# Attention scores from two rounded four-byte parts on two row groups instead of three bfloat16 parts on four column groups

**Profile.** How to read it: one execution, slowest core, us unless ns; L and a number is a source line. 1 busy time by engine, 2 the same in 40 slices (tenths; PEclk the granted TensorE clock), 3 DMA queues, 4 the chain that set the end, 5 groups by cost and what they waited for, 6 DMA issues and landing times.

```text
span 488.4 us, 10543 instructions
## 1 busy us (share of the span) xinstructions
PE 457.2 (94%) x4249; PEld 229.2 (47%) x4249; DVE 197.8 (41%) x753; ACT 319.1 (65%) x418; POOL 155.1 (32%) x182
## 2 busy tenths in 40 slices
PE   6989999999999999999999988689999999999983
PEld 4432333334343343433343334347777777776531
DVE  5740310015562136530565756503343433433346
ACT  2739999999999999899999983313333323322314
POOL 4100000000103711027213736421656666666500
PEclk9989999999999999999999997899999999999997
DMA  4277869930000100001000117033654656610183
GB/s 112 64 163 161 183 148 333 368 125 2 1 1 23 53 18 1 1 14 53 24 2 16 36 42 241 5 87 108 182 158 142 192 167 187 177 41 20 28 331 86
DMA packets 51403, 50.01 MB, mean 102 GB/s; under 512 B 7415, under 2 KB 43519, under 8 KB 51354
## 3 DMA queue, kind: packets, MB, share of 16 engines
q1 hardware_dynamic: 46746, 43.22, 31.3%
q0 software_dynamic: 4608, 6.11, 3.9%
HBM read 29.64 MB, written 22.82 MB: 107 GB/s over the span
## 4 chain that ended last, share of the span: by engine, by line
PE 83%; DVE 6%; ACT 5%; issue 2%; DMA 2%; POOL 1%; SPq 0%; ACTq 0%; POOLq 0%; DVEq 0%
PE banks L751 22%; PE banks L765 21%; PE banks L938 15%; PE banks L957 8%; ACT probs L588 3%; PE banks L891 3%; PE banks L700 2%; PE banks L925 2%; PE banks L778 2%; PE banks L795 1%; POOL slots_dram L486 1%; PE banks L817 1%; PE banks L686 1%; PE banks L986 1%; DVE stats L1414 1%
## 5 line engine op out<-in xcount | busy, mean ns | idle before, releaser
L588 ACT ACTIVATE probs<-banks 128x1024 f32<-128x1024 f32 x256 | 239.6, 1075 | 17.9 <-PE banks L751 17.6
L751 PE MATMUL banks<-region,kst 75*32 75x512 bf16 x2048 | 137.7, 380 | 1.5 <-ACT probs L588 1.5
L765 PE MATMUL banks<-probs,vals 128*32 128x512 f32 x1024 | 132.9, 594 | 0.5 <-ACT probs L588 0.5
L495 POOL DMA_INDIRECT routed_dram<-region x80 | 78.2, 977 | 61.4 <-DVE region L1392 41.6
L751 PEld LDWEIGHTS banks<-region,kst 75*32 75x32 bf16 x2048 | 48.4, 95 | 101.6 <-issue 50.9
L486 POOL DMA_INDIRECT slots_dram<-rows,slot_u x64 | 62.7, 980 | 95.7 <-DVE slot_u L1291 77.7
L640 ACT ACTIVATE xnT<-banks 128x320 f32<-128x320 f32 x64 | 28.0, 437 | 81.1 <-PE banks L938 81.1
L938 PE MATMUL banks<-region 128*128 128x320 f32 x256 | 75.4, 437 | 1.8 <-ACT region L632 0.9
L938 PEld LDWEIGHTS banks<-region 128*128 128x128 f32 x256 | 45.8, 190 | 24.7 <-issue 9.2
L1381 DVE TENSOR_TENSOR region<-xnT,banks 128x320 f32<-128x320 f32 x64 | 31.2, 488 | 53.4 <-ACT xnT L640 53.4
L478 POOL COPY rows<-xf 128x512 f32<-128x512 f32 x14 | 8.0, 612 | 140.8 <-DVE xf L1209 139.4
(11 more groups left out here) (187 smaller groups left out, 368.1 us busy)
## 6 DMA issues: line engine op xcount, KB each, us to landing
slots_dram<-blank SPq DMA_DIRECT2D x16, 325.0 KB, 9.7
region<-slots_dram SPq DMA_DIRECT2D x32, 130.0 KB, 2.3
routed_dram<-zeros SPq DMA_DIRECT2D x16, 256.0 KB, 8.0
region<-L_ffn_wg_dram SPq DMA_DIRECT2D x16, 256.0 KB, 3.4
region<-L_ffn_wu_dram SPq DMA_DIRECT2D x16, 256.0 KB, 3.9
region<-L_ffn_wd_dram SPq DMA_DIRECT2D x16, 256.0 KB, 2.8
region<-qsplit SPq DMA_DIRECT2D x9, 384.0 KB
probs<-routed_dram SPq DMA_DIRECT2D x2, 1024.0 KB, 8.5
```

Source lines behind the costliest of these rows:

```text
L495: gp.indirect_dma_start(out=routed_dram[:, :], out_offset=bass.IndirectOffsetOnAxis(ap=yrow[:, k % XR, c:c + 1].bitcast(U32), axis=0), in_ ...
L588: sc.activation(probs[:, p % PBUFS, :], banks[:, s:s + 2, :].rearrange("p a n -> p (a n)"), ACT.Exp, scale=SCALE).then_inc(exp_done, 1)
L751: last = te.matmul(banks[cg * VW:(cg + 1) * VW, 2 * (p % SBUFS) + j, :].rearrange("p (h n) -> p h n", h=REP), kst[:, keys + cg * VW:keys + ...
L765: mm = te.matmul(banks[32 * g:32 * g + VW, PV_BANK, :], vals[:, g, (t // KT) * KT + kt, :], probs[:, (p - 1 + g // 2) % PBUFS, g % 2 * CH: ...
```

**Timings so far.**

| | before |
|---|---|
| median of three runs | 489.53 us |
| the profiled execution's own time | 490.11 us |
| its span in the profile | 488.4 us |
| TensorE busy | 457.2 us (94%) |
| ScalarE busy | 319.1 us (65%) |
| VectorE busy | 197.8 us (41%) |
| mean granted TensorE clock | 0.979 |
| exponentials, L588 | 256, first starts at 36.7 us, last at 288.3 us |
| score products, L751 | 2048, 137.7 us busy |
| products with the values, L765 | 1024, 132.9 us busy |

**Reference program.**

```python
q = (x @ Wq).reshape(B, T, 16, 8)
k = (x @ Wk).reshape(B, T, 4, 8)
v = (x @ Wv).reshape(B, T, 4, 8)
k = jnp.repeat(k, 4, axis=2); v = jnp.repeat(v, 4, axis=2)
scores = jnp.einsum('bqhd,bkhd->bhqk', q, k) * 8 ** -0.5
weights = jax.nn.softmax(scores, axis=-1)
out = jnp.einsum('bhqk,bkhd->bqhd', weights, v)
return out.reshape(B, T, 128) @ Wo
```

**Patch.** A part is now a four-byte value rounded to the float32r format, and there are two parts instead of three. A stack of one side has 32 rows of part products and 2 rows for the shift, 34 in all; heads 0 to 7 lie in rows 0 to 33 and heads 8 to 15 in rows 64 to 97. A pair's scores are two products of 128 keys by 512 queries, one on each half of the rows, into two banks. The stacks come back from DRAM as float32 (`qlanded`, `klanded`) and are copied into `qst` and `kst` with rounding: the keys of a chunk once, on ScalarE (chunk 0) and VectorE, the queries of each tile on VectorE into one of two buffers. GpSimd clears the rows of the shift. The general path becomes short loops, and one idle product stands before the first score in place of four.

```diff
-NPART = 3
+NPART = 2
+SIDE = 64
+ROWS = SIDE + STACK
+HALF = GROUPS // 2
+AHEAD = 2
...
-        kst = sb("kst", [STACK, CHUNKS * GROUPS * CH], BF16)
+        kst = sb("kst", [ROWS, CHUNKS * HALF * CH], F32R)
+        qst = sb("qst", [ROWS, AHEAD, HEADS // 2, P], F32R)
...
             def read_q(c, tokens, landed):
                 sp.wait_ge(q_stored[c], 16)
-                for a in range(NPART):
-                    sp.dma_start(qst[a * PROD:(a + 1) * PROD, :].rearrange("p (h n) -> p h n", h=HEADS)[:, :, tokens],
-                                 qsplit.rearrange("(h d) c n -> (d c) h n", d=HD)[:, :, tokens]).then_inc(landed, 16)
+                for side in range(2):
+                    for a in range(NPART):
+                        at = side * SIDE + a * PROD
+                        sp.dma_start(qlanded[at:at + PROD, :].rearrange("p (h n) -> p h n", n=TOK)[:, :, tokens],
+                                     qsplit[side * SIDE:(side + 1) * SIDE].rearrange("(h d) c n -> (d c) h n", d=HD)[:, :, tokens]).then_inc(landed, 16)
...
             def read_k(b):
                 sp.wait_ge(k_stored[b], 16 * NPART)
-                for a in range(NPART):
-                    sp.dma_start(kst[a * PROD:(a + 1) * PROD, 2 * b * GROUPS * CH:2 * (b + 1) * GROUPS * CH].rearrange("p (h n) -> p h n", n=CH),
-                                 ksplit[a, 2 * b:2 * b + 2].rearrange("c (h d) a n -> (d a) (c h) n", d=HD)).then_inc(k_stacked[b], 16)
+                if b:
+                    sp.wait_ge(k_rounded[0], 1)
+                    sp.wait_ge(k_rounded[1], 1)
+                for c in range(2):
+                    for side in range(2):
+                        for a in range(NPART):
+                            at = side * SIDE + a * PROD
+                            sp.dma_start(klanded[at:at + PROD, c * HALF * CH:(c + 1) * HALF * CH].rearrange("p (h n) -> p h n", n=CH),
+                                         ksplit[a, 2 * b + c, side * HALF * HD:(side + 1) * HALF * HD].rearrange("(h d) a n -> (d a) h n", d=HD)).then_inc(k_stacked[b], 16)
...
             def score_pair(p):
 
                 t, kt = p // SEG, p % SEG // 2
-                for j in range(2):
-                    g = 2 * (p % 2) + j
-                    keys = (t // KT) * (2 * GROUPS * CH) + (kt // CT * GROUPS + g) * CH + kt % CT * P
-                    asked = qst.rearrange("r (h n) -> r h n", n=TOK)[:, g * REP:(g + 1) * REP, t * P:(t + 1) * P]
-                    for cg in range(P // VW):
-                        last = te.matmul(banks[cg * VW:(cg + 1) * VW, 2 * (p % SBUFS) + j, :].rearrange("p (h n) -> p h n", h=REP),
-                                         kst[:, keys + cg * VW:keys + (cg + 1) * VW], asked, start=True, stop=True)
+                g = p % 2
+                if p % SEG == 0:
+                    pe.wait_ge(q_rounded, t + 1)
+                    if t % KT == 0:
+                        pe.wait_ge(k_rounded[t // KT * 2], 1)
+                if p % (KT * SEG) == SEG // 2:
+                    pe.wait_ge(k_rounded[t // KT * 2 + 1], 1)
+                keys = ((t // KT * 2 + kt // CT) * HALF + g) * CH + kt % CT * P
+                for side in range(2):
+                    rows_of = slice(side * SIDE, side * SIDE + STACK)
+                    last = te.matmul(banks[:, 2 * (p % SBUFS) + side, :].rearrange("p (h n) -> p h n", h=REP),
+                                     kst[rows_of, keys:keys + P], qst[rows_of, t % AHEAD, g * REP:(g + 1) * REP, :], start=True, stop=True)
                 last.then_inc(scores_ready, 1)
...
-            idle_products(4, xnT[:, 1, :], CH)
+            idle_products(1, xnT[:, 1, :], CH)
             pe.wait_ge(values_ready, 1)
-            pe.wait_ge(rows_set, 32)
-            pe.wait_ge(k_stacked[0], N_STACK)
-            pe.wait_ge(q_first, N_STACK)
...
+            def low_q(c):
 
                 dve.wait_ge(q_hi, c + 1)
-                if c >= 2:
-                    dve.wait_ge(q_split, c - 1)
-                ve.tensor_tensor(qrest[:, c % 2, :], banks[:, 2 + c, :], qparts[:, c % QBUFS, 0, :], ALU.subtract).then_inc(q_rest, 1)
+                ve.tensor_tensor(qparts[:, c % QBUFS, 1, :].bitcast(F32R), banks[:, 2 + c, :], qparts[:, c % QBUFS, 0, :], ALU.subtract).then_inc(q_split, 1)
...
-            def lo_q(c):
-
-                dve.wait_ge(q_mid, c + 1)
-                ve.tensor_tensor(qparts[:, c % QBUFS, 2, :], qrest[:, c % 2, :], qparts[:, c % QBUFS, 1, :], ALU.subtract).then_inc(q_split, 1)
...
+            def round_k(c, done):
+                dve.wait_ge(k_blank, 2)
+                dve.wait_ge(k_stacked[c // 2], K_STACK)
+                ve.tensor_copy(kst[:, c * HALF * CH:(c + 1) * HALF * CH], klanded[:, c % 2 * HALF * CH:(c % 2 + 1) * HALF * CH]).then_inc(done, 1)
+
+            def round_q(t, done=None):
+                dve.wait_ge(q_blank, 2 * (t + 1))
+                dve.wait_ge(q_stacked[t // CT] if t else q_first, Q_STACK)
+                if t >= AHEAD:
+                    dve.wait_ge(scores_ready, (t - AHEAD + 1) * SEG)
+                ve.tensor_copy(qst[:, t % AHEAD], qlanded.rearrange("r (h n) -> r h n", n=TOK)[:, :, t * P:(t + 1) * P]).then_inc(done or q_rounded, 1)
...
             def take(t):
 
                 dve.wait_ge(pv_ready, t + 1)
                 ve.tensor_copy(attT[:, t % CT, :], banks[:, PV_BANK, :]).then_inc(pv_taken, 1)
+                if t + AHEAD < TILES:
+                    round_q(t + AHEAD)
...
             take(2)
+            round_k(2, k_rounded[2])
+            round_k(3, k_rounded[3])
             divide(2)
...
+            round_q(13)
             divide(11)
             copy_back(2)
             norms(2)
             norms_again(2)
             divide(12)
+            round_q(14)
```

More of the change, by code:

```diff
@@ L9 @@
 U32 = mybir.dt.uint32
+F32R = mybir.dt.float32r
 ALU = mybir.AluOpType
@@ L77, in dram @@
             return nc.dram_tensor(name, shape, dt, kind="Internal").ap()
-        qsplit = dram("qsplit", [P, NPART, TOK], BF16)
-        ksplit = dram("ksplit", [NPART, CHUNKS, GROUPS * HD, NPART, CH], BF16)
-        shift_dram = dram("shift_dram", [NPART, HEADS * TOK], BF16)
+        qsplit = dram("qsplit", [P, NPART, TOK])
+        ksplit = dram("ksplit", [NPART, CHUNKS, GROUPS * HD, NPART, CH])
+        shift_dram = dram("shift_dram", [NPART, HEADS * TOK])
         slots_dram = dram("slots_dram", [E * CAP, ROW])
@@ L141, in build @@
         NM = HEADS * TILES
[L142 to L145, removed]
         probs = sb("probs", [P, PBUFS, 2 * CH])
+        rowmax = probs[:, 0, 0:NM]
+        shift_parts = probs[:, 1, 0:NPART * NM].rearrange("p (a n) -> p a n", a=NPART)
+        qchosen = probs[:, 3, 0:2 * P].rearrange("p (r n) -> p r n", r=2)
+        shiftT = probs[:, 2, 0:NPART * NM].rearrange("p (k a n) -> p k a n", a=NPART, n=P)
         attT = sb("attT", [P, CT, CH])
@@ L179, in build @@
         rows = sb("rows", [P, CT, TOPK, ROW])
+        klanded = rows[0:ROWS].rearrange("p t j w -> p (t j w)")[:, 0:2 * HALF * CH]
         blank = sb("blank", [P, SC, ROW])
@@ L210, in build @@
         vals_zero = sem("vals_zero")
-        rows_filled = sem("rows_filled")
-        rows_set = sem("rows_set")
+        zeros_ready = sem("zeros_ready")
+        k_blank = sem("k_blank")
+        q_blank = sem("q_blank")
         blank_ready = sem("blank_ready")
@@ L239, in build @@
         q_first = sem("q_first")
+        k_rounded = [sem(f"k_rounded{c}") for c in range(CHUNKS)]
+        k_rounded_early = sem("k_rounded_early")
+        q_rounded = sem("q_rounded")
+        q_shifted = sem("q_shifted")
+        q_chosen = [sem(f"q_chosen{r}") for r in range(2)]
         bound_ready = sem("bound_ready")
@@ L315, in build @@
         wd_v = wd.rearrange("e (c p) d -> p e c d", p=P)
-        N_STACK = 16 * NPART
+        Q_STACK = 16 * 2 * NPART
+        K_STACK = 16 * 2 * NPART * CHUNKS // BATCH
         @block.sync
@@ L331, in _ @@
             sp.dma_start(wo_s[:], Wo).then_inc(cent_loaded, 16)
[L332 to L335, removed]
             def write_q(c):
@@ L379, in _ @@
                 sp.wait_ge(shift_stored, 16 * NPART)
-                sp.wait_ge(rows_set, 32)
-                sp.dma_start(qst[SHIFT0:STACK, :], shift_dram[:, :]).then_inc(shift_stacked, 16)
+                sp.wait_ge(q_blank, 2 * TILES)
+                for side in range(2):
+                    sp.dma_start(qlanded[side * SIDE + SHIFT0:side * SIDE + STACK, :],
+                                 shift_dram[:, side * HEADS // 2 * TOK:(side + 1) * HEADS // 2 * TOK]).then_inc(shift_stacked, 16)
+            sp.wait_ge(zeros_ready, 1)
             sp.wait_ge(blank_ready, 2)
@@ L452, in _, with blank_q @@
             gp.memset(vals[:, :, :, HD:HD + 1], 1.0).then_inc(vals_zero, 1)
+            def blank_q(t):
+                for side in range(2):
+                    at = side * SIDE + SHIFT0
```

(124 more changed lines are left out.)

37 lines of the change are left out of this document (8 added, 29 removed).

**After the run.** Change in run time: -0.83%.

The changed kernel takes 484.44 us, the median of five executions (484.16 to 486.77), beside 489.29 us before, again of five (488.33 to 489.86). The ratio is 0.9917, with a 95% interval of 0.9889 to 0.9944. The medians differ by 4.85 us, and the ratio stands for 4.1 us (2.7 to 5.4): about half of the 8.5 us that were forecast.

What follows compares the result with a forecast made beforehand. ScalarE's exponentials were taken to bound the attention, with TensorE nearly level; 12 us won less 3.5 given back made about 8.5 us less, predicted 481.0 us, range 476.5 to 488.5.

Steps and rivals of the forecast that it cites:

- a later start and a slower clock: At the start of the attention: more transfers, a rounding copy and one idle product for four give back about 1.5 us.
- TensorE's need for two pairs: In the attention: scores of two pairs fall from 0.87 to about 0.43 us, so TensorE needs 1.3 of 1.84 us.
- the part behind the attention: After the last exponential: the tail and the expert stage were to stay as they are.
- About 14 us of the attention were lost to TensorE: In the attention: ScalarE's loss to TensorE, in waits and small gaps; 12 of the 14 us taken as won.
- waits on VectorE: Routing steps where TensorE waits on VectorE, 5.1 us before; a copy for each tile there gives back about 2 us.
- ScalarE's exponentials are the floor of the attention: In the attention: each exponential needs 0.921 us, two pairs 1.84 us, and 256 of them 235.8 us.
- The strongest way to a slower kernel: In the attention: rounded products cost what four-byte ones do, two pairs 2.58 us, about 580 us in all; slower 0.17.
- loads of weights that cannot hide: On TensorE in the attention: weight loads left uncovered would give some 500 us; slower as a whole 0.17.

**Why the forecast of 8.5 us was twice what came.**

The direction was right and the time lay inside the range that was given, but not by the way that was forecast: the attention, from the start of the first exponential to the end of the last, was to gain about 10 us and gained 1.3 (252.64 to 251.33). The 8.7 us that it fell short have two causes, and each is a mis-sized term of the sum: a half clock at its start (4.6 us, where 1.5 were put on a later start and a slower clock together), and TensorE's need for two pairs (1.66 us where 1.3 were forecast), to which the other 4.1 us are put down. That the kernel came out at about half of the forecast and not lower is luck: in the profiles the first exponential came 0.7 us earlier, where a later start was forecast, and the part behind the attention, which was to stay, was 1.3 us shorter.

**TensorE's need: changing the shape of the weights costs 0.33 us, there and back.** The forecast took the scores of two pairs from 0.87 to 0.43 us, and so TensorE's need for two pairs from 1.73 to 1.3 us, on the assumption that the rounded four-byte products stream like bfloat16 ones and that nothing else changes. It measured 1.66 us: 0.66 for the scores and 1.00 in place of 0.86 for the products with the values, which the change does not touch. Slow streaming is not the reason: where the first three pairs of scores follow each other with nothing between, at the full clock, the third begins 0.235 us after the second, so two pairs stream in 0.47 us. Nor did the products with the values become slower: in a kernel that does two groups of them in a row the two take 1.86 us, which is 2 x 0.86 and 0.14 once. What is left is 0.19 us in the scores and 0.14 with the values, 0.33 us, lost where one kind follows the other: 0.47 + 0.86 + 0.33 is the 1.66 found.

A tiny product of 4 columns with 32 columns of weights, put between the two score pairs, shows the same loss. In the changed kernel, whose score weights have 34 rows by 128 columns, it raised two pairs from 1.66 to 2.00 us, by 0.34. In the kernel before, where every score and every product with the values has 32 columns of weights, two pairs stayed at 1.72 us with it. There it started among scores on other columns of the array, so that a part of the 0.34 may be the loss of that; the 0.33 us above do not hang on it. That the shape costs without a change of type is seen in the kernel before: float32 products with the values (32 columns of weights) are followed by scores after 0.86 us, but by a float32 turn with 128 columns of weights after 0.96.

The Trainium skill, in "TensorEngine Tiling (Array Packing)", section "Tiling Modes", under "Key Properties", says that a change of tiling mode, unlike a mere change of tile, drains TensorE. The two runs with the tiny product agree: 0.34 us where the mode changes, nothing visible where it does not.

**What that was worth.** About 14 us of the attention were lost to TensorE before the change, and the forecast won 12 of them, less 2 for waits on VectorE, 10 in all. With the clock kept up, by four idle products ahead of the first score in place of one, the exponentials ran for 246.70 us instead of 252.64: 5.9 us. TensorE has 0.18 us to spare in each 1.84 us instead of 0.54, so a turn or a projection between pairs still holds ScalarE up; with the clock kept up it waited 6.5 us for scores between 40 and 330 us, against 10.3 before. The 2 us on VectorE did not come: TensorE's waits for the routing choices were 5.2 us, 5.1 before. That the missing 4.1 us follow from the 0.33 is argued from these lengths; no run has the new scores without the change of shape.

**The clock at the start.** TensorE ran one idle product and was then quiet until the first score at 35.40 us; its clock was granted at 1.00 up to 36 us, fell to 0.50 and came back behind 51 us. The first 13 exponentials took 16.54 us instead of 11.97, so the clock alone cost 4.6 us. With four idle products in place of one and nothing else changed, the clock stayed at 1.00 through the attention, the exponentials ran for 246.70 us instead of 251.33, and the kernel took 480.15 us instead of 484.44 (ratio to the kernel before 0.9824, interval 0.9788 to 0.9860, against 0.9917, interval 0.9889 to 0.9944). So 4.3 us, about half of the 9.1 between 489.29 and 480.15, were lost through the one part of the change that looked like a mere saving of idle work. One execution of each kernel shows its clock over time; the mean clock was 0.965 to 0.972 in all five of the changed kernel and 0.975 to 0.994 in all ten with four idle products. The forecast had read 0.67 us for each of eight instructions of the idle products in the kernel before; the clock was at half there from 30.7 to 34.1 us, and at the full clock the eight took 3.70 us in place of 5.38.

The 9.1 us with four idle products are more than the forecast and do not bear it out either. Of the 10.5 us between the profile of the kernel before and the last one taken with four idle products, 6.0 lie in the attention, 2.6 in an earlier first exponential (34.08 in place of 36.66 us) and 1.9 behind the attention.

The Trainium skill, in "TensorE: Matmul & The Clock Gate", Part 1, says that the engine's clock is either at 1.2 or at 2.4 GHz and that the low one is the default, which activity lifts. The granted clock of these stretches, 0.50 and 1.00 with mixtures where it turned, agrees on the two levels; with the tiny product between the scores it was 0.50 while TensorE shows as busy in 44.00 of 44.00 us, so that there activity by itself did not lift it.

**What the forecast had right.** ScalarE's exponentials are the floor of the attention: they kept 0.920 us each. The strongest way to a slower kernel, rounded products as dear as the four-byte products with the values, did not happen: two score pairs take 0.66 us, not 1.72. It also named loads of weights that cannot hide, at some 500 us and without a working; a loss of that kind, between products, did come, but TensorE's 1.66 us stayed under ScalarE's 1.84.

**What stays open.** The kernel before with one idle product also lost its clock, but got it back some 6 us after the first score, and took 489.18 us, the same as with four (ratio 1.0012, 0.9990 to 1.0033). The new scores kept it low for some 16 us after theirs, and with the tiny product between them, at the cost of about half of the 53 us that this kernel took more, until behind 100 us. That the longer low stretch comes from the form of the new products is likely from these three, but no run here isolates it. Nor do four idle products keep the clock up in every kernel: with them and the products with the values in groups of two it fell to half from 40.0 to 43.4 us. That the stall is in the loading of weights, rather than elsewhere in the change of shape, was not shown either. Putting two groups of products with the values together, to halve the changes of shape, raised the time to 501.60 us, with a new wait of TensorE of 0.65 us in every four pairs for a free bank.

**What to carry to other kernels.**

Before products of one shape of weights are interleaved with products of another, count the changes of shape as work: here 0.33 us for each one there and back, which ate most of what the halved scores saved. Do not cut idle products ahead of a dense stage by counting the time that they take; read the granted clock of the first microseconds of the stage with and without them. A gain that is spread over a stage and a loss at its start show up apart only if both are read from the trace, as the length of the first few steps and the length of the rest.

**What the runs showed of the hardware that was not expected.**

Two products on rows 0 to 33 and 64 to 97 of the array into two banks do run side by side (they start 0.004 us apart), and float32r products of 512 columns cost nothing like the float32 ones: two pairs, four products, take 0.66 us with the loss at the changes of shape included, where eight float32 instructions on four column groups take 0.86 us before. TensorE's granted clock, once at half behind a single idle product, stayed there for 6.8 us with the old scores (32.7 to 39.5 us), for 13.7 us with the new ones (37.6 to 51.3) and for 64.9 us with a tiny product between them (37.6 to 102.5), although TensorE shows as busy without a break from 56 to 100 us of the last (44.00 of 44.00 us).
